# Causal mask and cross-attention denominators moved from TensorE to other engines, in a reordered software pipeline

### What is the reference?

```python
# _layernorm and layernorm over the last axis; g, b: ln_g, ln_b
def xattn(q_in, kv, mask):            # 16 heads of 8
    q, k, v = heads(q_in @ Wq.T + bq), heads(kv @ Wk.T + bk), heads(kv @ Wv.T + bv)
    s = where(mask == 0, -1e9, q @ k.T / sqrt(8))
    return merge(softmax(s) @ v) @ Wo.T + bo

def ffn(x):                           # 16 heads of 64
    h = layernorm(x, g, b)
    q, k, v = heads(h @ Wq), heads(h @ Wk), heads(h @ Wv)
    q, k = l2norm(q) * q_scale, l2norm(k) * k_scale
    s = where(causal, q @ k.T * 10, -1e9)
    h = layernorm(merge(softmax(s) @ v) @ Wo, g, b)
    gate = softmax(h @ gate_w + gate_b)
    hid = gelu(einsum('bsd,edf->bsef', h, w1) + b1)
    return layernorm(einsum('bse,bsed->bsd', gate, einsum('bsef,efd->bsed', hid, w2) + b2), g, b)

x = x + tanh(g_xattn) * xattn(_layernorm(x), ctx, mask)
out = x + tanh(g_ffn) * ffn(_layernorm(x))
```

### What does the change do?

- The causal rows are no longer put into PSUM by PE. DVE adds them to the scores as it takes these out of PSUM (b_causal), takes the maximum from SBUF, and POOL subtracts it (b_shifted), which DVE did before.
- The cross-attention's denominators are no longer matmuls. DVE sums the exponentials over the keys (x_summed) and takes 16 reciprocals per row instead of 128; POOL scales the exponentials before they are transposed (x_probs); ACT copies the weighted sum to SBUF (x_attended), which DVE did with a multiplication.
- The lists of all engines are in another order, and several steps belong to an earlier or a later iteration: the cross-attention's transposes and weighted sum, k_proj and the gate steps one later, the transposes of x and of the context at the end of one earlier.
- The inputs have semaphores of their own for x, context and mask, and SP's loop is unrolled.

PE's list in one full iteration, each step with the lag of its tile:

before: b_out 6, q turned 4, x scores 2, x and context turned 1, k turned 4, a_n turned 3, x projections 1, b probabilities turned 5, causal rows and b scores 4, b_n turned 6, q_proj 3, gate 6, x probabilities turned 2, b weighted 5, x weighted and denominators 2, v_proj 4, k_proj 3, x_out 2.

after: b_n turned 7, x scores 2, x probabilities turned 3, k_proj 4, x weighted 3, q turned 4, x_out 3, b weighted 6, gate 7, x projections 1, a_n turned 3, k turned 4, b_out 6, q_proj 3, b probabilities turned 5, b scores 4, x and context turned 0, v_proj 4.

The diff, cut to what is named here (of the reordered lists the new ones, in part):

```diff
-        ident_r = sb("ident_r", [P, P], F32R)
-        causal_r = sb("causal_r", [P, C, S], F32R)
...
-        x_rs = sb("x_rs", [P, P])
+        x_sum = sb("x_sum", [P, 2 * C])
         bv_rep = sb("bv_rep", [P, P])
+        x_rs = sb("x_rs", [P, 2 * C])
...
-        inputs_in = [sem(f"inputs_in{p}") for p in range(2)]
+        x_ins, c_ins, m_ins = ([sem(f"{n}{p}") for p in range(2)] for n in ("x_ins", "c_ins", "m_ins"))
...
@@ gpsimd, body @@
+                if has(t, 2):
+                    done(pool, "x_sum_inv", n[2])
+                    pool.tensor_tensor(x_sh[:, :, :], x_sh[:, :, :], x_rs[:, :].unsqueeze(2).to_broadcast([P, 2 * C, S]),
+                                       ALU.mult).then_inc(s["x_probs"], 1)
...
+                if has(t, 4):
+                    done(pool, "b_maxed", n[4])
+                    pool.tensor_tensor(b_sh[:, :, :], b_sh[:, :, :], b_mx[:, :].unsqueeze(2).to_broadcast([P, 2 * C, S]),
+                                       ALU.subtract).then_inc(s["b_shifted"], 1)
...
@@ scalar, body: first part @@
+                if has(t, 5):
+                    done(act, "v_projected", n[5])
+                    act.copy(a_v[:, at[5], :], flat(ps_t)).then_inc(s["v_copied"], 1)
+                if has(t, 3):
+                    done(act, "x_probs_turned", n[3])
+                    act.copy(x_pT[:, :, :, :, :].rearrange("p b j h q -> p (b j h q)"), flat(ps_t)).then_inc(s["x_probs_copied"], 1)
+                if has(t, 7):
+                    done(act, "h_low", n[8])
+                    done(act, "b_turned", n[7])
+                    act.activation(b_hT[:, :], ps_y[:, 0:P], ACT.Identity, scale=cols[:, ROW_G:ROW_G + 1],
+                                   bias=cols[:, ROW_B:ROW_B + 1]).then_inc(s["b_scaled"], 1)
+                if has(t, 4):
+                    done(act, "k_projected", n[4])
+                    act.activation(a_sq[:, :, :].rearrange("p h d -> p (h d)"), flat(ps_q), ACT.Square).then_inc(s["k_squared"], 1)
+                if has(t, 3):
+                    done(act, "x_weighted", n[3])
+                    act.copy(x_aT[:, :], ps_x[:, 0:P]).then_inc(s["x_attended"], 1)
+                if has(t, 4):
+                    done(act, "q_turned", n[4])
+                    act.copy(flat(a_qT), flat(ps_t)).then_inc(s["q_copied"], 1)
                     done(act, "k_sumsq", n[4])
                     act.activation(a_lnss[:, 1, :], a_ss[:, 1, :], ACT.Ln, bias=eps2[:, 2:3]).then_inc(s["k_log"], 1)
                     done(act, "k_log", n[4])
                     act.activation(a_r[:, 1, :], a_lnss[:, 1, :], ACT.Exp, scale=-0.5).then_inc(s["k_rnorm"], 1)
+                if has(t, 5):
+                    done(act, "b_shifted", n[5])
+                    act.activation(flat(b_p), flat(b_sh), ACT.Exp).then_inc(s["b_exped"], 1)
+                if has(t, 3):
+                    done(act, "a_moments", n[3])
+                    act.activation(a_ln[:, 0:1], a_mv[:, 1:2], ACT.Ln, scale=1.0 + EPS, bias=eps2[:, 1:2]).then_inc(s["a_log_var"], 1)
+                    done(act, "a_log_var", n[3])
+                    act.activation(a_ln[:, 1:2], a_ln[:, 0:1], ACT.Exp, scale=-0.5).then_inc(s["a_rstd"], 1)
...
@@ vector, body @@
+                if has(t, 4):
+                    done(dve, "k_squared", n[4])
+                    dve.tensor_reduce(a_ss[:, 1, :], a_sq[:, :, :], AX_X, ALU.add).then_inc(s["k_sumsq"], 1)
+                if has(t, 3):
+                    done(dve, "x_out", n[3])
+                    dve.scalar_tensor_tensor(x1_all[:, bass.ts(t - 3, D)], ps_x[:, P:2 * P], tanh_g[:, 0:1], x_keep[:, at[3], :], ALU.mult,
+                                             ALU.add).then_inc(s["x1_made"], 1)
+                    done(dve, "x1_made", n[3])
+                    dve.bn_stats(a_stat[:, :], x1_all[:, bass.ts(t - 3, D)]).then_inc(s["a_stats"], 1)
+                    done(dve, "a_stats", n[3])
+                    dve.bn_aggr(a_mv[:, :], a_stat[:, :]).then_inc(s["a_moments"], 1)
+                if has(t, 7):
+                    done(dve, "g_projected", n[7])
+                    dve.tensor_tensor(b_gl[:, :], ps_y[:, 0:E], gate_bb[:, :], ALU.add).then_inc(s["g_biased"], 1)
+                if has(t, 4):
+                    done(dve, "k_rnorm", n[4])
+                    dve.tensor_tensor(a_qk[:, 1, :, :], ps_q[:, :, :].rearrange("p a (h d) -> p (a h) d", d=S),
+                                      a_r[:, 1, :].unsqueeze(2).to_broadcast([P, HF, S]), ALU.mult).then_inc(s["k_normed"], 1)
+                if has(t, 3):
+                    done(dve, "a_rstd", n[3])
+                    dve.tensor_scalar(a_n[:, :], x1_all[:, bass.ts(t - 3, D)], a_mv[:, 0:1], a_ln[:, 1:2], ALU.subtract,
+                                      ALU.mult).then_inc(s["a_normed"], 1)
+                if has(t, 5):
+                    done(dve, "b_exped", n[5])
+                    dve.tensor_reduce(b_sum[:, :], b_p[:, :, :], AX_X, ALU.add).then_inc(s["b_summed"], 1)
+                    done(dve, "b_summed", n[5])
+                    dve.reciprocal(b_rs[:, :], b_sum[:, :]).then_inc(s["b_sum_inv"], 1)
...
+                if has(t, 2):
+                    done(dve, "x_exped", n[2])
+                    dve.tensor_reduce(x_sum[:, :], x_sh[:, :, :], AX_X, ALU.add).then_inc(s["x_summed"], 1)
...
+                if has(t, 2):
+                    done(dve, "x_summed", n[2])
+                    dve.reciprocal(x_rs[:, :], x_sum[:, :]).then_inc(s["x_sum_inv"], 1)
...
+                if has(t, 4):
+                    done(dve, "b_scored", n[4])
+                    dve.tensor_tensor(b_sh[:, :, :], b_log, causal.unsqueeze(1).to_broadcast([P, 2 * C, S]),
+                                      ALU.add).then_inc(s["b_causal"], 1)
+                if has(t, 3):
                     done(dve, "q_rnorm", n[3])
                     dve.tensor_tensor(a_qk[:, 0, :, :], ps_q[:, :, :].rearrange("p a (h d) -> p (a h) d", d=S),
                                       a_r[:, 0, :].unsqueeze(2).to_broadcast([P, HF, S]), ALU.mult).then_inc(s["q_normed"], 1)
+                if has(t, 4):
+                    done(dve, "b_causal", n[4])
+                    dve.tensor_reduce(b_mx[:, :], b_sh[:, :, :], AX_X, ALU.max).then_inc(s["b_maxed"], 1)
...
-                    done(dve, "b_scored", n[4])
-                    dve.tensor_reduce(b_mx[:, :], b_log, AX_X, ALU.max).then_inc(s["b_maxed"], 1)
-                    done(dve, "b_maxed", n[4])
-                    dve.tensor_tensor(b_sh[:, :, :], b_log, b_mx[:, :].unsqueeze(2).to_broadcast([P, 2 * C, S]),
-                                      ALU.subtract).then_inc(s["b_shifted"], 1)
...
-                    done(dve, "x_weighted", n[2])
-                    dve.reciprocal(x_rs[:, :], ps_x[:, 2 * P:3 * P]).then_inc(s["x_sum_inv"], 1)
-                    done(dve, "x_sum_inv", n[2])
-                    dve.tensor_tensor(x_aT[:, :], ps_x[:, 0:P], x_rs[:, :], ALU.mult).then_inc(s["x_attended"], 1)
...
@@ tensor, body @@
-                    for i in range(2):
-                        pe.matmul(ps_s[:, i, :], ident_r[:, :], causal_r[:, :, :].rearrange("p c k -> p (c k)"),
-                                  start=True, stop=True)
...
-                    for h in range(2):
-                        for j in range(4):
-                            last = pe.matmul(ps_x[32 * j:32 * (j + 1), 2 * P:3 * P], v_mask[:, h, 32 * j:32 * (j + 1)],
-                                             x_pT[:, :, j, h, :], start=(h == 0), stop=(h == 1))
-                    last.then_inc(s["x_weighted"], 1)
...
```

More of the change, by code:

```diff
@@ L238, in hold, with done, landed, places @@
                 eng.sem_inc(passed, 1)
[L240 to L270, removed]
+        def done(eng, product, value):
+            if value > 0:
+                eng.wait_ge(s[product], min(value, TILES))
+        def landed(eng, sems, tile, each=1):
+            eng.wait_ge(sems[tile % 2], 16 * each * (tile // 2 + 1))
+        def places(t):
+            return {k: t + 1 - k for k in range(9)}, [(t + k) % 2 for k in range(LAGS)]
+        def has(t, k):
+            return 0 <= t - k < TILES
         def hid_bank(k):
@@ L314, in _ @@
             sp.dma_start(w2_whole[:, :, :], w2.rearrange("e (c p) d -> p (e c) d", p=P)).then_inc(w2_in, 16)
[L315 to L321, removed]
+            for t in range(TILES - 2):
+                sp.wait_ge(s["x_biased"], t + 1)
+                load(t + 2)
             sp.wait_ge(gT_done, GROUPS)
@@ L355, in _, with body @@
                 pool.dma_start(tile[:, :], v.partition_broadcast(P)).then_inc(bcast_in, 16)
[L358 to L361, removed]
+            def body(t):
+                n, at = places(t)
+                if has(t, 7):
+                    done(pool, "b_scaled", n[7])
                     pool.tensor_copy(h_hi[:, bass.ts(t - 7, P)], b_hT[:, :]).then_inc(s["h_high"], 1)
-                if static == 1:
+                if t == 2:
@@ L364, in body @@
```

(180 more changed lines are left out.)

322 lines of the change are left out of this document (105 added, 217 removed).

### What did one profiled run look like?

One profiled execution on the slowest core, in us unless ns is written; L12 is line 12 of the kernel. 1 busy time (PEld: TensorE's weight loads), 2 busy tenths in 40 slices (PEclk: granted clock), 3 DMA queues, 4 the chain that ended last, 5 costly groups with the idle time before them and its releaser, 6 DMA issues.

```text
span 550.6 us, 13244 instructions
## 1 busy us (share of the span) xinstructions
PE 480.9 (87%) x5095; PEld 392.8 (71%) x5095; DVE 435.0 (79%) x789; ACT 372.3 (68%) x657; POOL 170.9 (31%) x194
## 2 busy tenths in 40 slices
PE   3346668899999999999999886789999999999994
PEld 2234547788888888888887775658888888888882
DVE  1725897898889888898888855178888988988997
ACT  3426547578878878778786754387776777776772
POOL 2613416444664456644565314040000000000000
PEclk9998898899999999999999998799999999999997
DMA  7910000000000000000000000027100240040030
GB/s 205 316 48 15 16 3 15 14 3 17 17 16 16 1 18 15 18 13 5 2 3 1 2 3 1 1 49 148 57 2 0 59 115 0 18 153 0 0 76 19
DMA packets 20990, 20.41 MB, mean 37 GB/s; under 512 B 6485, under 2 KB 14354, under 8 KB 20930
## 3 DMA queue, kind: packets, MB, share of 16 engines
q1 hardware_dynamic: 20090, 19.28, 13.4%
q0 software_dynamic: 128, 0.20, 0.2%
q10 hardware_dynamic: 720, 0.20, 0.2%
HBM read 18.56 MB, written 1.11 MB: 36 GB/s over the span
## 4 chain that ended last, share of the span: by engine, by line
PE 76%; DVE 10%; ACT 7%; SPq 5%; issue 2%; DMA 1%; DVEq 0%; ACTq 0%
PE ps_t L848 11%; PE ps_q L836 8%; PE ps_q L838 8%; PE ps_q L837 8%; PE ps_y L871 5%; PE ps_t L836 4%; PE ps_t L837 4%; PE ps_t L838 4%; PE ps_s L938 3%; PE ps_s L962 3%; PE ps_s L837 3%; PE ps_s L838 3%; PE ps_s L836 3%; ACT a_kT L468 2%; PE ps_s L887 2%; PE ps_x L972 2%
## 5 line engine op out<-in xcount | busy, mean ns | idle before, releaser
L778 DVE TENSOR_TENSOR hid_lo<-hid,hid_hi 128x512 fp32r<-128x512 f32 x128 | 90.0, 706 | 19.9 <-ACT hid_hi L555 17.5
L547 ACT ACTIVATE hid<-ps_s,cols 128x512 f32<-128x512 f32 x64 | 44.0, 689 | 23.4 <-PE ps_s L838 21.1
L547 ACT ACTIVATE hid<-ps_t,cols 128x512 f32<-128x512 f32 x64 | 44.1, 689 | 21.5 <-PE ps_t L838 21.5
L836 PE MATMUL ps_q<-hid_hi,w_hi 128*128 128x512 f32 x128 | 50.9, 398 | 0.4 <-DVE hid_lo L778 0.3
L837 PE MATMUL ps_q<-hid_lo,w_hi 128*128 128x512 f32 x128 | 50.7, 396 | 0.0
L838 PE MATMUL ps_q<-hid_hi,w_lo 128*128 128x512 f32 x128 | 50.4, 394 | 0.0
L848 PE MATMUL ps_t<-cst,a_qk 128*128 128x128 f32 x256 | 36.0, 286 | 13.8 <-DVE a_qk L633 10.3
L416 POOL TENSOR_TENSOR y_v<-y_mv,eps 128x4 f32<-128x4 f32 x3 | 0.6, 200 | 145.8 <-DVE y_mv L748 145.8
L555 ACT CAST hid_hi<-hid 128x512 fp32r<-128x512 f32 x64 | 39.8, 622 | 5.7 <-ACT hid L547 0.4
L375 POOL TENSOR_TENSOR b_sh<-b_sh,b_rs 128x1024 f32<-128x1024 f32 x16 | 30.4, 1902 | 40.7 <-DVE b_rs L625 40.7
L848 PEld LDWEIGHTS ps_t<-cst,a_qk 128*128 128x128 f32 x256 | 29.4, 146 | 18.1 <-ACT a_qT L455 13.1
(11 more groups left out here) (185 smaller groups left out, 1394.7 us busy)
## 6 DMA issues: line engine op xcount, KB each, us to landing
gate_rows<-gates_dram SPq DMA_DIRECT2D x32, 256.0 KB, 6.6
w_whole<-in_L_ffn_w_dram SPq DMA_DIRECT2D x1, 2048.0 KB, 9.9
x_in<-in_x_dram SPq DMA_DIRECT2D x16, 64.0 KB, 1.8
m_in<-in_mask_BxSxS_if_dram SPq DMA_DIRECT2D x32, 32.0 KB, 2.2
c_in<-in_ctx_dram SPq DMA_DIRECT2D x15, 64.0 KB, 1.9
out_dram<-y_all SPq DMA_DIRECT2D x3, 256.0 KB, 2.4
wqkv_whole<-in_L_ffn_Wq_dram SPq DMA_DIRECT2D x1, 512.0 KB, 3.5
wqkv_whole<-in_L_ffn_Wk_dram SPq DMA_DIRECT2D x1, 512.0 KB, 4.4
```

The costliest lines, as they stand in the source:

```text
L547: act.activation(hid[:, k % RING, :], hid_bank(k), ACT.Gelu_apprx_tanh, bias=cols[:, ROW_B1 + k:ROW_B1 + k + 1]).then_inc(hid_done, 1)
L778: dve.tensor_tensor(hid_lo[:, k % RING, :], hid[:, k % RING, :], hid_hi[:, k % RING, :].bitcast(F32), ALU.subtract).then_inc(lo_done, 1)
L836: pe.matmul(o, l_hi, r_hi, start=start, stop=False)
```

### How fast was the old version?

| | before |
|---|---|
| time, median of 3 runs | 552.96 us (552.74 to 553.1) |
| the profiled execution's own time | 552.41 us |
| its span | 550.6 us |
| PE busy | 480.9 us (87%) |
| DVE busy | 435.0 us (79%) |
| ACT busy | 372.3 us (68%) |
| POOL busy | 170.9 us (31%) |
| share of PE in the chain that ended last | 76% |

### What was expected?

PE sets the pace at 17.35 us per tile; 16.4 us of work plus 0.6 to 1.0 waiting gains 0 to 4 us, the ramps perhaps 1 to 3 more. Predicted 548.5 us, range 539 to 557.

### What happened to the run time?

Run time went down by 0.61%.

The changed kernel takes 549.31 us (median of 20 runs, 545.75 to 552.57), the one before 552.13 us beside it (551.03 to 554.2). The ratio is 0.9939, with a 95% interval of 0.9917 to 0.9961: 0.6% faster. The profiled execution took 550.11 us, with a span of 548.0 (before: 552.41 and 550.6).

A forecast was written before the change was run, and what follows sets the result against it.

The forecast's parts named there:

- The work on TensorE: Steady tile loop: removing causal matmuls (0.46 us) and denominators (0.44 and a little) saves 0.9 us per tile, at most 15 us.
- VectorE's work: Steady tile loop: exchanged passes add 0.2 us on DVE, about 15.8 us per tile, so it would not be full.
- A wait of 0.6 to 1.0 us for a_n: Per tile, a_n ends about 5.2 us after k_proj; PE has only about 4.2 us of work before turning it.
- ScalarE's exponential: Between k_proj and a_n: ACT's new list puts tile t-5's 1.04 us exponential there, along with the q copy.
- The slow side: PE's scores or transposes wait a second time: period 17.8 us, kernel near 557 us; chance of slower 0.30.
- A steady period of 17.0 to 17.4 us: Tile loop: 16.4 us of work plus 0.6 to 1.0 waiting, gaining 0 to 4 us over about 12 full iterations.
- The ramps: Outside the full iterations: work taken from PE counts in part and the first tile starts sooner, perhaps 1 to 3 us.
- the first tile no longer waits for its mask: First tile: no more waiting for the mask, one of two reasons for the ramps' 1 to 3 us; no separate size.

### Why was the prediction right, and where it was not?

The kernel was forecast at 548.5 us, 4.5 us faster than before, on the ground that most of the matmul time saved per tile would come back as a wait of TensorE. It took 549.31 us against 552.13, 2.8 us faster. The steady loop returned all that was saved and more, for a larger reason than the one named: three small VectorE scalings became longer beside POOL's passes, and with another form of them the changed kernel took 538.9 us. The first tiles made up for the slower loop. That the total came out so near is luck in part.

- **The work on TensorE, 0.9 us less per tile: right.** Its busy time fell from 17.1 to 16.1 us per tile, by the windows from 120 to 270 us.
- **VectorE's work, forecast at 15.8 us per tile from the passes exchanged: mis-sized, and the step that failed.** It was 17.1. Three small scalings out of SBUF, x_n, gates and a_n, grew from 0.34, 0.21 and 0.46 us to 1.14, 0.56 and 0.96, and each ended within 0.1 us of the POOL pass beside it. The sum took each group's duration from the old trace as fixed, and counted POOL's two added passes only against POOL's own time. The old trace had the sign: one a_n of 1.78 us, and two gates of 1.19, each ending within 0.1 us of a POOL pass.
- **This is the main cause of the lost gain, and it was shown.** With another form of these three instructions (with an accumulator output), which took 0.41, 0.19 and 0.40 us for a_n, gates and x_n inside a POOL pass, the changed kernel went from 549.3 to 538.9 us, its period (the time from one tile to the next) from 17.70 to 16.74. The same form in the kernel before changed nothing (551.2 against 551.9). On x_n alone it gave 542.5 us. With the form on all three the kernel's output is no longer the reference's, on x_n alone it still is. The Trainium skill, SBUF — State Buffer, section Who interferes with whom, states a rule for this: VectorE and GpSimd share a pair of SBUF ports, a tensor_scalar can take it in its two-port mode, and the one of the two engines that issues second then blocks until the other's instruction ends, while the form with an accumulator does not take the pair. The trace agrees with the blocking and with the form's exception: the end times above, and the accumulator form at 0.40. b_n, the same operation out of PSUM, took 0.39 to 0.41 us throughout. On the order of issue the trace does not decide: x_n started 0.02 us ahead of the POOL pass that it ended behind, with the POOL pass before that just ending.
- **A wait of 0.6 to 1.0 us for a_n, because TensorE has too little work between k_proj and a_n's transpose: the size was right, part of the reason wrong.** With the three scalings in the other form 0.74 us of it remained; from the end of k_proj to the end of a_n 4.9 us passed, where 5.2 was forecast, and TensorE had 4.3 us of work in between, where 4.2 was forecast. But ScalarE's exponential, blamed for part of it, holds nothing up: moved behind a_n's deviation, the wait stayed at 0.7 and the period at 16.72. a_n follows the scaling of k on VectorE, and this in turn follows the gate's addition, which waited 0.2 us for TensorE. In the changed kernel the wait was 1.3 us, this and the lengthening of the scalings together.
- **The slow side, a second wait of TensorE with a period of 17.8 us and the kernel near 557: it came in the steady loop, and not in the total.** TensorE's score matmuls of the cross-attention waited 0.35 us per tile for the causal addition, which empties their bank. With the other form on x_n alone this wait was gone, so it came from the long scalings and not from the new addition by itself.
- **A steady period of 17.0 to 17.4 us: too short by 0.3.** It was 17.70, slower than the 17.35 before: TensorE's 16.1 us and the two waits.
- **The ramps (the filling and emptying of the pipeline), forecast at 1 to 3 us, gave 4.9** and carry the result: 4.2 us are gained by the fifth tile and 0.7 at the end, against 2.3 lost from tile 4 to tile 15, where 0 to 4 of gain were forecast. The early part comes with the denominators' move: in the new order with both pieces of work back the fifth a_n started at 123.7 us, with only the causal rows back at 118.4, in the changed kernel at 118.3 (before: 122.5); TensorE's granted clock over the first 80 us was 0.79 in the first of these and 0.82 in the second, so that a small part may be the clock's. Which link of the first tiles it shortens was not isolated. The reason given, that the first tile no longer waits for its mask, does not show: its a_n started at 42.4 us, before at 41.5. The two errors, of opposite sign, cancelled, and nothing in the forecast saw that they would.
- **The parts of the change.** The new order with the old work takes 569.0 us, 17 us more than the kernel before. Moving the denominators takes it to 558.7, moving the causal rows too to 549.3. The second step is not just 0.46 us of matmuls per tile: VectorE empties the scores' bank in one pass instead of two, and TensorE's wait for it fell from 1.2 to 0.4 us. How the moves would do in the old order was not tried, so whether the new order helps at all stays open.

### What carries over to other kernels?

Before moving a pass to POOL, look up which small SBUF-to-SBUF scalings of VectorE will run beside POOL's passes, and price each as if it ended with the pass, not with its old duration. Look in the old trace for single instances of such a group that are longer than the rest and end with another engine's instruction. Once the engine is on the chain, most of such a lengthening goes into the period: here 1.4 us of VectorE's time less per tile took 0.96 off it. With several engines near full, sum the path through the new lists, not the work of each engine, and count the filling and emptying of the pipeline apart from its steady part.

### What did the runs show of the hardware?

A tensor_scalar of 128x8 elements took 0.56 us when it started 0.09 us into a POOL pass of 0.62, and 0.20 to 0.22 in the steady loops of the kernel before and of the one with the new order alone, where the POOL pass beside it had 0.1 us left; one of 128x128 took 0.34 us with POOL idle and 1.14 when it started 0.02 us ahead of a POOL pass of 1.04, behind which it ended (the pass before it on POOL was then just ending). With an accumulator output the same 128x128 scaling takes 0.40 us and its read 0.08, beside POOL or not. The effect was not confined to scalings, nor to VectorE. Two high-low subtractions of the weights with both inputs in SBUF took 4.48 us in the kernel before, with POOL idle. In the changed one they took 6.19, and the POOL pass that started 0.17 us behind the first took 3.88 instead of 1.90:

```profile
71.20 6.19 DVE L599 TENSOR_TENSOR w_lo<-w_whole,w_hi 128x2048 fp32r<-128x2048 f32 x2
71.37 3.88 POOL L391 TENSOR_TENSOR b_sh<-b_sh,b_mx 128x1024 f32<-128x1024 f32 x1 [2.93 <-DVE b_mx L700]
```

The three durations alone, 2.28, 1.90 and 2.28 us, add up to 6.46, nearly the 6.19 that passed, as if they had taken turns. No run isolates what this cost the kernel.
